# A fused attention and mixture-of-experts block: the setup rearranged, one inverse root merged, matmuls on constants at the start

## What was changed

Five edits. (1) The eight small preparations of VectorE run as the `other` chain inside the second inverse root, behind the statistics of tiles 2 and 3, and no longer ahead of them. (2) In slot 2 only the statistics of tiles 4 to 7 are taken ahead of `drive` and `scan`. (3) Their variances are put beside those of h in the root that follows `scan` in the same slot (24 columns wide), and the scale and shift are written behind it. (4) The load of x for tiles 2 to 7 becomes two, for tiles 2 and 3 and for tiles 4 to 7. (5) TensorE does six matmuls of the identity with 512 columns of constants into `ps_xT` as soon as the constants are there, ahead of the first transpose.

```diff
-            sp.dma_start(xt[:, 2 * TT:, :], xg[:, 2 * TT:, :]).then_inc(S.xrest, 16)
+            sp.dma_start(xt[:, 2 * TT:4 * TT, :], xg[:, 2 * TT:4 * TT, :]).then_inc(S.x_mid, 16)
+            sp.dma_start(xt[:, 4 * TT:, :], xg[:, 4 * TT:, :]).then_inc(S.xrest, 16)
...
-            def x_stats(part, first, tiles):
-
-                link = chained(S.ln1_step, 11, step(part, 2))
+            def x_moments_of(part, first, tiles):
+
                 g = tiles * TT
                 moments = x_moments[:, first * TT:first * TT + g, :]
-                statistics(link, lambda k: xt[:, first * TT + k, :], moments, g, carry=False)
+                statistics(chained(S.ln1_step, 11, step(part, 2)), lambda k: xt[:, first * TT + k, :], moments, g, carry=False)
+                return moments
+
+            def x_stats(part, first, tiles, other):
+
+                moments = x_moments_of(part, first, tiles)
+                g = tiles * TT
                 n = slice(0, g)
-                root_and(nothing, S.ln1_step, 11, 3, step(part, 2), variance(moments, n), n)
+                root_and(other, S.ln1_step, 11, 3, step(part, 2), variance(moments, n), n)
                 scale_shift(moments, n, rs_a[:, first * TT:first * TT + g], nm_a[:, first * TT:first * TT + g], S.a_rs)
...
-            def roots(t, th, tr, other):
+            def roots(t, th, tr, other, with_x=False):
...
+                    if with_x:
+                        last = variance(x_rest, nx)()
                     return last
-                root_and(other, S.root_step, 9, 1, t, fill, slice(0 if th else 2 * TT, 3 * TT if tr else 2 * TT))
+                root_and(other, S.root_step, 9, 1, t, fill,
+                         slice(0, NEWTON) if with_x else slice(0 if th else 2 * TT, 3 * TT if tr else 2 * TT))
+                if with_x:
+                    scale_shift(x_rest, nx, rs_a[:, 4 * TT:], nm_a[:, 4 * TT:], S.a_rs)
...
-            def small_things():
-
-                link(vec_.tensor_copy(pb_hi[:], pb))
+            def small_things(gap):
+
+                def linked(ins):
+                    chain[0] += 1
+                    ins.then_inc(S.v_step, 1)
+                    gap()
+                    dve.wait_ge(S.v_step, chain[0])
+
+                linked(vec_.tensor_copy(pb_hi[:], pb))
...
-            x_stats(0, 0, 2)
+            x_stats(0, 0, 2, nothing)
             rotation()
             dve.wait_ge(S.con_in, 16)
             dve.wait_ge(S.consts_in, 48)
-            small_things()
             x_arrived(1)
-            x_stats(1, 2, 2)
+            x_stats(1, 2, 2, small_things)
 
             def slot(at):
                 if at(0).n == 2:
-                    x_stats(2, 4, NT - 4)
+                    dve.wait_ge(S.xrest, 16)
+                    x_moments_of(2, 4, NT - 4)
...
-                    roots(at(2), at(2), at(3), (lambda gap: list_rows(at(4), gap)) if at(4) else nothing)
+                    roots(at(2), at(2), at(3), (lambda gap: list_rows(at(4), gap)) if at(4) else nothing, at(0).n == 2)
...
             pe.wait_ge(S.con_in, 16)
+            for _ in range(6):
+                pe.matmul(ps_xT, ident, con[:, C_ID:C_ID + TILE], start=True, stop=True)
```

More of the change, by code:

```diff
@@ L287, in block_kernel @@
         ps_total = [ps[i // 2][:, i % 2, :].rearrange("p (t d) -> p t d", d=D) for i in range(NT)]
-        names = """x0 x1 xrest vec_in time_in con_in consts_in down_in pads ends padded
+        names = """x0 x1 x_mid xrest vec_in time_in con_in consts_in down_in pads ends padded
             decay_out setup_w setup_s angle_step v_step p_step split_hi split_lo
@@ L853, in residual @@
                 vec_.tensor_tensor(at, at, o_n[:], ALU.add).then_inc(S.c_x2, 1)
-            def roots(t, th, tr, other):
-                nh, nr = slice(0, 2 * TT), slice(2 * TT, 3 * TT)
+            def roots(t, th, tr, other, with_x=False):
+                nh, nr, nx = slice(0, 2 * TT), slice(2 * TT, 3 * TT), slice(2 * TT, NEWTON)
                 def fill():
@@ L968, in x_arrived @@
                 else:
-                    dve.wait_ge(S.xrest, 16)
+                    dve.wait_ge(S.x_mid, 16)
             angle = chained(S.angle_step, 12, step(0, 1))
@@ L994, in rotation @@
                 angle(vec_.tensor_scalar(decay[:, 0:L], con[:, C_TIME:C_TIME + L], 0.0, small[:, 3:4], ALU.is_gt, ALU.mult))
-            def small_things():
-                link(vec_.tensor_copy(pb_hi[:], pb))
[L999 to L1005, removed]
+            x_rest = x_moments[:, 4 * TT:, :]
+            def small_things(gap):
[5 more added lines that the diff above has]
+                linked(vec_.tensor_copy(pb_hi[:], pb))
+                linked(vec_.tensor_tensor(pb_lo, pb, pb_hi[:].bitcast(F32), ALU.subtract))
+                linked(vec_.tensor_scalar(pb, pb_hi[:].bitcast(F32), con[:, C_ROW:C_ROW + 1], None, ALU.mult))
+                linked(vec_.scalar_tensor_tensor(pb_rows[:], pb_lo, con[:, C_ROW + 1:C_ROW + 2], pb, ALU.mult, ALU.add))
+                linked(vec_.tensor_scalar(ones_r[:], con[:, 0:P], 0.0, 1.0, ALU.mult, ALU.add))
+                linked(vec_.tensor_copy(less_b[:], con[:, C_LESS:C_LESS + P]))
+                linked(vec_.tensor_copy(next_free[:], con[:, C_CAP:C_CAP + E]))
+                linked(vec_.tensor_copy(next_dest[:], con[:, C_J:C_J + J]))
                 vec_.tensor_copy(carrier[:, 0:1], con[:, 0:1]).then_inc(S.setup_w, 1)
```

## The program it belongs to

```python
x = L0_attn_x                      # (16, 256, 128), float32
x = x + layernorm(attn(layernorm(x)))
x = x + layernorm(ffn(layernorm(x)))

# attn: three projections, a gated input, a decaying complex recurrence over the 256 positions
psi, phi = complex(x @ W_psi.T + b_psi), complex(x @ W_phi.T + b_phi)
U = sigmoid(x @ W_gate.T + b_gate) * psi
H = causal_convolution(U, exp((-exp(log_gamma) + i * omega) * t * |dt|))
return (complex(proj(H.real), proj(H.imag)) * conj(phi)).real   # proj: centre, divide by the deviation

# ffn: 8 experts, top 2, hidden size 512
logits = x @ gate_w.T;  top_v, top_i = top_k(logits, 2);  w = softmax(top_v)
return sum over the two experts of w * ((silu(x @ wg.T) * (x @ wu.T)) @ wd.T)
```

## The kernel as it stood

| | |
|---|---|
| median of 3 runs | 418.97 us (417.96 to 419.5) |
| the profiled execution, its own time | 419.92 us |
| its span in the trace | 418.1 us |
| busy: PE, VectorE (DVE), ScalarE (ACT), GpSimd (POOL) | 328.1, 293.7, 243.5, 178.1 us |
| VectorE busy from 30 to 46 us, from 46 to 60 us | 15.55 of 16 us, 13.25 of 14 us |
| chain that ended last, by engine | PE 57%, DVE 25%, issue 7%, ACT 7% |

### Profiler output for the unedited kernel

How to read it: one execution, slowest core, us unless ns; L and a number is a source line. 1 busy time by engine, 2 the same in 40 slices (tenths; PEclk the granted TensorE clock), 3 DMA queues, 4 the chain that set the end, 5 groups by cost and what they waited for, 6 DMA issues and landing times.

```text
span 418.1 us, 8053 instructions
## 1 busy us (share of the span) xinstructions
PE 328.1 (78%) x1977; PEld 269.2 (64%) x1977; DVE 293.7 (70%) x1128; ACT 243.5 (58%) x666; POOL 178.1 (43%) x245
## 2 busy tenths in 40 slices
PE   0658086939494878999999999999999999994670
PEld 0236082818282666978798879788888888883230
DVE  5899999999999987678694876857333333330396
ACT  3753337575757466585865686756666666662054
POOL 0000000056575636834685477578764434434000
PEclk9999576887888699999999999999999999999595
DMA  7622020113130013111211122223421111101935
GB/s 220 220 75 76 0 78 6 69 19 110 20 109 19 32 38 97 50 44 44 62 52 51 41 66 64 53 59 90 110 78 51 40 53 52 38 28 32 353 94 151
DMA packets 30108, 30.77 MB, mean 74 GB/s; under 512 B 4352, under 2 KB 24832, under 8 KB 30064
## 3 DMA queue, kind: packets, MB, share of 16 engines
q1 hardware_dynamic: 25744, 21.33, 18.1%
q0 software_dynamic: 4320, 8.92, 6.5%
HBM read 18.23 MB, written 12.01 MB: 72 GB/s over the span
## 4 chain that ended last, share of the span: by engine, by line
PE 57%; DVE 25%; issue 7%; ACT 7%; DMA 2%; POOL 0%; SPq 0%; DVEq 0%; POOLq 0%; ACTq 0%
PE ps L1404 21%; PE ps L1421 14%; PE ps L1411 7%; PE ps L1313 3%; DVE g L836 3%; DVE rot L816 3%; PE ps L1500 3%; DVE stats L772 3%; ACT h_n L533 2%; PE ps L1337 2%; PE ps L1338 2%; PE ps L1324 2%; PE ps L1395 1%; DVE front L1229 1%; PE ps L1354 1%
## 5 line engine op out<-in xcount | busy, mean ns | idle before, releaser
L414 POOL DMA_INDIRECT lists<-rows,slot_u x64 | 81.8, 1278 | 19.6 <-issue 19.2
L445 POOL DMA_INDIRECT results<-y_out,x_in x71 | 71.3, 1004 | 12.7 <-POOL carrier L444 10.2
L1421 PE MATMUL ps<-w_down,h_T 128*128 x568 | 75.2, 275 | 0.9 <-ACT y_out L622 0.9
L1229 DVE TENSOR_TENSOR front<-ps,x_c 128x512 f32<-128x512 f32 x71 | 49.0, 690 | 33.9 <-PE ps L1404 28.5
L1421 PEld LDWEIGHTS ps<-w_down,h_T 128*128 128x128 f32 x568 | 69.0, 192 | 1.3 <-issue 1.3
L1404 PE MATMUL ps<-w_hi,pb_hi 128*128 x142 | 62.3, 439 | 5.0 <-DVE front L1229 5.0
L617 ACT ACTIVATE h_T<-ps 128x512 f32<-128x512 f32 x71 | 43.1, 607 | 31.7 <-PE ps L1411 31.6
L1223 DVE TENSOR_TENSOR pb_rows<-ps,pb_hi 128x128 fp32r<-128x128 f32 x71 | 20.5, 288 | 55.8 <-ACT pb_hi L607 55.6
L1404 PE MATMUL ps<-w_lo,pb_hi 128*128 x142 | 56.1, 395 | 0.0
L1404 PE MATMUL ps<-w_hi,pb_rows 128*128 x142 | 56.0, 394 | 0.0
L612 ACT ACTIVATE x_c<-ps 128x512 f32<-128x512 f32 x71 | 43.2, 609 | 19.5 <-PE ps L1404 19.2
(11 more groups left out here) (172 smaller groups left out, 662.6 us busy)
## 6 DMA issues: line engine op xcount, KB each, us to landing
x_in<-lists SPq DMA_DIRECT2D x71, 65.0 KB, 1.9
raw<-experts SPq DMA_DIRECT2D x8, 512.0 KB, 3.9
w_hi<-results SPq DMA_DIRECT2D x8, 512.0 KB, 7.3
w_down<-experts SPq DMA_DIRECT2D x8, 256.0 KB, 4.4
out<-xt SPq DMA_DIRECT2D x8, 256.0 KB, 2.5
results<-y_out,x_in POOLq DMA_INDIRECT x71, 2.3
lists<-rows,slot_u POOLq DMA_INDIRECT x64
lists<-raw SPq DMA_DIRECT2D x8, 65.0 KB
```

Of the source, the lines that this page charges most:

```text
L414: nc.gpsimd.indirect_dma_start(lists, bass.IndirectOffsetOnAxis(ap=slot_u[:, t.mod, j:j + 1], axis=0), rows[:, t.mod, j // TOPK, j % TOPK, ...
L445: nc.gpsimd.indirect_dma_start(results, bass.IndirectOffsetOnAxis(ap=x_in[:, t.mod, DEST:DEST + 1].bitcast(U32), axis=0), y_out[:, t.mod % ...
L1229: vec_.tensor_tensor(hidden[:, t.mod % 2, :], ps_gu(t, 1), silu[:, t.mod % 2, :], ALU.mult).then_inc(S.m_h, 1)
L1421: last = pe.matmul(ps_y, h_T[:, t.mod % 2, c * P:(c + 1) * P], w_down_cols[:, bass.ds(col + c * D, D)], start=(c == 0), stop=(c == IC - 1))
```

## On the chip

The edit saved 0.5% of the run time.

| | before | after |
|---|---|---|
| median of 8 runs | 418.96 us (417.96 to 419.58) | 416.71 us (415.64 to 417.63) |
| ratio, 95% interval | | 0.995 [0.9938, 0.9962] |
| profiled execution, own time | 419.92 us | 416.86 us |
| its span | 418.1 us | 415.0 us |
| mean granted TensorE clock | 0.92 | 0.91 |

The change takes 2.25 us off the median (interval 1.6 to 2.6). The two profiled executions lie 3.1 us apart; the one of before was 0.96 us above its median, so not all that the two traces show belongs to the change.

The account below looks back on a forecast made before the run. VectorE, without a gap worth naming from the first gated product at 20.58 us until far into the attention tiles, was taken as the bound; 1.7 + 0.5 = 2.2 us off 418.97 us gave 416.8 us, range 414.6 to 419.4 us.

Parts of the forecast that it names:

- If later stages just shift: Condition on the sum: stages after the early savings only move earlier, so 2.2 us off 418.97 us gives 416.8 us.
- The way to a loss: Before the projection: all six constant matmuls run slow, to 17.8 us; first gated product 1.5 us later, time about 419.5 us.

## Review

### Why the prediction was right

The prediction was 416.8 us, by two terms off the kernel before: 1.7 us for the merged root and 0.5 us for a TensorE that is ready earlier. Measured: 416.71 us, and in the traces of the two kernels 1.65 and 0.42 us. The first term is shown, the second only agrees: that the total came within 0.1 us is in part luck. Two places in the program serve as marks below. The first gated product is VectorE's first operation on a result of the projection; the turning back in slot 2 is the large operation right behind the root of h.

- **The main cause is the merged root: 1.65 us.** The prediction read VectorE as having no gap between the first gated product and far into the attention tiles, so that the nine operations taken out of slot 2 come off the end, less one variance operation and wider operands. From the first gated product to the turning back in slot 2 VectorE takes 27.72 us before and 26.07 us after, and the stretches behind are equal (13.30 and 20.55 us in both). With only the root merged the kernel was 2.67 us faster (interval 1.7 to 3.9) and that stretch was 26.08 us; with all of the change but the root it was 1.0 us faster (0.2 to 1.6) and the stretch was 27.72 us. Twenty-four columns instead of eight cost 0.02 us an operation. The Trainium skill, VectorE: DVE Perf Modes, section Rules for kernel authors, advises to minimize the count of chained operations; the trace agrees: eight instructions fewer, 1.65 us.

- **The matmuls on constants: near in the net, which is a small difference of large terms and not shown to be theirs.** Forecast were a start at 7.6 us, an end at 15.5 us, and a product 0.5 us earlier. They started at 8.43 us, the transposes behind them at 15.85 us; they held the transposes up by 2.38 us, and won 0.49 us between their start and the projection's, and 2.31 us in the projection (5.12 to 2.81 us), 0.42 us in sum. Alone they made the kernel 0.3 us faster, which is not clear of the scatter. Nor do the traces show the 0.42 us to be theirs. Counted from ScalarE's first normalization, which leaves out shifts of the whole start, the first gated product came 8.90 us later in the kernel before and 8.22 us later in the kernel with only the root merged, both without these matmuls, and 8.46 to 8.67 us later in the four kernels with six of them. The guess that three of the six would run slow was near: the twelve instructions took 7.59 us, where six slow and six fast ones would be 5.12 + 2.81 = 7.93 us. The Trainium skill, TensorE: Matmul & The Clock Gate, section What's actually happening, names two levels of the clock, 1.2 and 2.4 GHz; the trace comes near that, with a ratio of 5.12 to 2.81 us, or 1.8, for the same work.

- **The weaving: worthless here, as forecast, but its size was missed.** The prediction put its saving on VectorE at about 1 us. The setup from the decay operation on takes 12.34 to 19.82 us before and 12.36 to 18.12 us after, 1.7 us less: the seventeen small operations of the root and the preparations used to wait each for the one just ahead of it, and now one chain works in the waits of the other. It bought only a longer wait, 2.04 us and not 0.76. With the weaving and the split load taken out again the gain was 2.36 us, no smaller than the whole's. This is the mis-sized term; it stood off the sum, so it cost nothing.

- **"If later stages just shift": so far as can be shown.** They shift by 2.07 us up to the scan of slot 6. Behind it the two profiled executions drift by 1.0 us more. Of this 0.67 us lies in the last sums, twenty matmuls, which took 11.36 us before at a granted clock of 0.78 and 10.69 us after at 0.82; the other 0.35 us is not traced to a cause. In the traces of the six other kernels, made of parts of the change or with four matmuls, the sums took 10.33 to 10.78 us, the kernel before with only the matmuls on constants (10.53) among them, so that 11.36 looks like that one execution and not like the change. It isn't settled, since only one execution of the kernel before was traced.

- **The way to a loss did not come.** It needed all six matmuls to run slow, to 17.8 us. The twelve instructions took 7.59 us in the changed kernel and 8.50 us at most in the others, not 10.2.

What the prediction did not say: six are too many. With four, the transposes start when ScalarE has normalized tile 0 (13.54 us), the fast rate still holds, the product starts at 18.12 us, and the kernel took 415.17 us, 3.4 us under the kernel before beside it (interval 2.6 to 4.6, for the whole change 1.6 to 2.6). Only then does the weaving pay: with four matmuls and without it the product waits for VectorE's setup until 19.79 us, and the kernel took 416.89 us, 2.5 us under the kernel before beside it (1.3 to 3.0). These intervals touch or overlap, so it is the traces that carry the ranking: the scan of slot 6 starts at 121.45 us with six woven, at 121.12 with four not woven and at 119.43 with four woven.

### What to carry to other kernels

Where two engines must both be ready for one instruction, a saving on either counts only up to the slack of the other: six matmuls without the weaving, four without it, and six with it all gave 2.3 to 2.5 us, and four with it gave 3.4 us, with intervals that touch or overlap and traces that show the slack. Find the engine that works without a gap, and take operations out of its queue by merging small dependent chains of one kind; of the whole change that was the part that paid nearly one for one (1.65 us, where the chain had taken 1.9). Filler matmuls that raise the clock ahead of the first real work have to end when its operands are there, not later: read from the trace what released the first real matmul, and size the filler to that.

### What the runs showed of the hardware

- The TensorE clock column says 1.00 in the stretch of the first projection of the kernel before, though its matmuls ran at about half the rate: 5.12 us, where the same six instructions take 2.81 us later. Further on the column does fall, to 0.5 for a projection of 5.46 us. At the start of the program the durations are the ones to read. Kernel before; stretch, length, TensorE's busy time and instructions, granted clock, DMA share, GB/s:

```profile
15.30:20.30 5.00, 4.96 (x7) 1.00 0.39 152
...
65.00:71.00 6.00, 5.83 (x8) 0.50 0.00 0
```

- When the rate rises is not fixed from run to run: twelve instructions on constants took 7.56 to 8.50 us, and the same projection without them 5.12 us in one kernel's execution and 4.44 us in another's. The load of the constants landed 4.6 to 5.7 us after its issue. In the four kernels with six matmuls on constants the first gated product started between 19.61 and 20.33 us, a scatter of 0.7 us and more than the 0.42 us between the two main traces.
- Linked operations of VectorE on 8 columns start every 0.20 us (9.79, 9.99, 10.19 us in the kernel before). With an independent one between them, a pair takes hardly longer than one did: in the kernel after 17.40 and 17.61 us for one chain, 17.48 and 17.69 for the other.

```profile
17.40 0.17 DVE L1023 COPY next_free<-con 128x8 f32<-128x8 f32 x1
17.48 0.16 DVE L741 SCALAR_TENSOR_TENSOR half<-t 128x8 f32<-128x8 f32 x1
17.61 0.17 DVE L1024 COPY next_dest<-con 128x8 f32<-128x8 f32 x1
17.69 0.16 DVE L744 SCALAR_TENSOR_TENSOR y_<-half,y_ 128x8 f32<-128x8 f32 x1
```

  The weaving of the two chains gave back 1.7 us. The Trainium skill, VectorE: DVE Perf Modes, section The DRAIN you can't avoid, measured no difference between eight copies with a semaphore after each and eight with one at the end. This trace shows a difference for small operations: two that wait for one another start 0.20 us apart, two that don't 0.08 us apart (kernel before, 11.20, 11.40 and 11.48 us), and the weaving, which leaves as many semaphores as before but fills the waits, saved 1.7 us.
